# The first query tile's scores in two matmuls instead of three, the second plane's conversion on three engines, and rows moved in pieces

**Trace summary.** One profiled execution on the slowest core, in us unless ns is written; L12 is line 12 of the kernel. 1 busy time (PEld: TensorE's weight loads), 2 busy tenths in 40 slices (PEclk: granted clock), 3 DMA queues, 4 the chain that ended last, 5 costly groups with the idle time before them and its releaser, 6 DMA issues.

```text
span 1546.3 us, 26023 instructions
## 1 busy us (share of the span) xinstructions
PE 1518.0 (98%) x8368; PEld 1328.6 (86%) x8368; DVE 1242.4 (80%) x2820; ACT 1236.8 (80%) x2867; POOL 888.4 (57%) x1208
## 2 busy tenths in 40 slices
PE   6999999999999999999999999999999999999997
PEld 6888888888888888888888888888888877888886
DVE  6888878787878787878787878787777877888888
ACT  5877898889888988898888889888988976555553
POOL 2667655665566557555765665566656734444444
PEclk9999999999999999999999999999999999999999
DMA  8455555556554655464546555654656541111100
GB/s 289 86 89 89 86 121 89 90 89 116 95 94 92 118 97 89 89 117 89 90 89 121 95 97 89 122 89 89 110 110 130 103 126 41 42 41 55 41 15 27
DMA packets 458632, 144.83 MB, mean 94 GB/s; under 512 B 435456, under 2 KB 449792, under 8 KB 458496
## 3 DMA queue, kind: packets, MB, share of 16 engines
q1 hardware_dynamic: 458496, 143.18, 47.5%
HBM read 25.70 MB, written 8.39 MB: 22 GB/s over the span
## 4 chain that ended last, share of the span: by engine, by line
PE 83%; DVE 9%; ACT 4%; issue 2%; POOL 2%; DMA 1%; DVEq 0%; SPq 0%; ACTq 0%
PE ring L816 46%; PE ring L891 14%; PE out_ps L905 10%; PE ring L1468 7%; PE out_ps L1492 3%; DVE beats L1289 1%; ACT probs L536 1%; DVE probs L725 1%; POOL kept_lo L1096 1%; DVE pT_lo L712 1%; DVE kT_lo L697 1%; DVE hid L1282 1%; PE ring L1425 1%; ACT x_hat L1129 1%; PE ring L844 1%
## 5 line engine op out<-in xcount | busy, mean ns | idle before, releaser
L434 POOL TENSOR_SCALAR probs<-probs,row_inv 128x512 f32<-128x512 f32 (+3 forms) x512 | 265.0, 540 | 461.6 <-DVE row_inv L734 461.6
L440 POOL TENSOR_TENSOR half_lo<-probs,half_hi 128x512 f16<-128x512 f32 (+3 forms) x512 | 437.4, 887 | 23.9 <-DMA turned_lo<-half_lo 19.1
L536 ACT ACTIVATE probs<-probs,neg_max 128x512 f32<-128x512 f32 (+3 forms) x512 | 284.6, 556 | 147.7 <-DVE neg_max L731 147.4
L731 DVE CUSTOM_DVE_ANT_0 probs<-probs,key_rel 128x512 f32<-128x512 f32 (+3 forms) x512 | 247.6, 502 | 56.6 <-DVE probs L725 2.0
L725 DVE TENSOR_SCALAR probs<-ring 128x512 f32<-128x512 f32 (+1 forms) x384 | 229.1, 597 | 55.5 <-PE ring L816 46.3
L495 ACT CAST half_hi<-probs 128x512 f16<-128x512 f32 (+3 forms) x512 | 207.5, 458 | 3.2 <-DMA turned_hi<-half_hi 2.4
L501 ACT ACTIVATE pT_hi<-turned_hi 128x1664 fp32r<-128x1664 f16 x128 | 204.3, 1596 | 0.0
L1096 POOL TENSOR_TENSOR kept_lo<-hid,kept_hi 128x512 fp32r<-128x512 f32 x62 | 103.1, 1692 | 141.8 <-ACT kept_hi L1160 141.8
L816 PE MATMUL ring<-kT_hi,qT_hi 128*128 128x512 f32 (+3 forms) x512 | 167.3, 327 | 4.2 <-DVE kT_lo L697 4.2
L816 PE MATMUL ring<-kT_lo,qT_hi 128*128 128x512 f32 (+3 forms) x512 | 165.9, 324 | 0.0
L891 PE MATMUL ring<-pT_lo,v_hi 128*128 128x512 f32 (+3 forms) x512 | 165.5, 323 | 0.0
(11 more groups left out here) (168 smaller groups left out, 4159.7 us busy)
## 6 DMA issues: line engine op xcount, KB each, us to landing
xin<-x SPq DMA_DIRECT2D x8, 512.0 KB, 4.9
attn_T<-out_T SPq DMA_DIRECT2D x7, 512.0 KB, 3.9
x<-x SPq DMA_DIRECT2D x7, 512.0 KB, 4.1
attn_in<-attn_T SPq DMA_DIRECT2D x7, 512.0 KB, 5.0
out<-y_out SPq DMA_DIRECT2D x7, 512.0 KB, 2.9
wq_raw<-wqT SPq DMA_DIRECT2D x4, 512.0 KB, 9.7
wk_raw<-wkT SPq DMA_DIRECT2D x4, 512.0 KB, 10.3
wv_raw<-wvT SPq DMA_DIRECT2D x4, 512.0 KB, 10.8
```

The source lines that it names most:

```text
L434: pool.tensor_scalar(blk, blk, row_inv[:, n:n + 1], PROB_SCALE, ALU.mult, ALU.mult).then_inc(probs_ready, 1)
L440: pool.tensor_tensor(half[1][:, cols], probs[:, AREA[i]:AREA[i] + WIDTH[i]], half[0][:, cols], ALU.subtract).then_inc(half_lo_ready, 1)
L536: act.activation(blk, blk, ACT.Exp, bias=neg_max[:, i:i + 1], scale=-1.0, accum_out=row_sum[:, n:n + 1]).then_inc(exp_done, 1)
L731: dve.tensor_tensor_reduce(blk, blk, key_rel[:, S - WIDTH[i]:S], -SLOPE[h], 3e38, ALU.add, ALU.min, neg_max[:, i:i + 1]).then_inc(max_read ...
```

**Old kernel.**

| | before |
|---|---|
| median of 3 executions | 1546.85 us (1545.67 to 1547.02) |
| profiled execution, its own time | 1548.2 us |
| its span | 1546.3 us, mean granted TensorE clock 0.995 |
| busy share of the span | TensorE 98%, VectorE 80%, ScalarE 80%, GpSimd 57% |
| chain that ended last | TensorE 83%, VectorE 9%, ScalarE 4% |
| lo plane's key tile 0 converted on VectorE (128x512), median | 770 ns |
| a narrow maximum on VectorE (128x128), 700 to 711 us | 0.29 us |
| a narrow exponential on ScalarE (128x128), 700 to 711 us | 0.39 us |
| start of q's first matmul in two slots that follow each other | 700.14 and 709.52 us |
| end of k's lo part, start of the scores that read it | 704.51 and 705.76 us |

**Reference program.**

```python
def _L0_attn_ref(resid_pre, Wq, Wk, Wv, Wo):
    b, s, d = resid_pre.shape
    q = (resid_pre @ Wq.T).reshape(b, s, H, DH)
    k = (resid_pre @ Wk.T).reshape(b, s, H, DH)
    v = (resid_pre @ Wv.T).reshape(b, s, H, DH)
    scores = jnp.einsum('bqhd,bkhd->bhqk', q, k) / math.sqrt(DH)
    scores = jnp.clip(scores, -1024.0, 1024.0)
    scores = scores + _alibi_mask(H, s, s)[None]        # causal, and a slope per head
    attn = jax.nn.softmax(scores.astype(jnp.float32), axis=-1).astype(q.dtype)
    z = jnp.einsum('bhqk,bkhd->bqhd', attn, v)
    return jnp.einsum('bqhd,ohd->bqo', z, Wo.reshape(d, H, DH))
...
h = _layernorm(x, axis=-1) * (1 + ca) + sa
x = x + ga * _L0_attn_ref(h, L0_attn_Wq, L0_attn_Wk, L0_attn_Wv, L0_attn_Wo)
h = _layernorm(x, axis=-1) * (1 + cb) + sb
x = x + gb * _L0_ffn_ref(h, ...)                         # gate, up, 2 of 4 kept, down
```

**Change tried.** Query tile 0 has 128 keys and had three passes of 128 columns. Now k's two planes lie side by side in one tensor, and one matmul of q_hi with the first 128 keys of both planes (2 x 128 columns) writes two separate column ranges of a PSUM bank; a second matmul adds q_lo x k_hi to the first range. The two ranges have to be summed: ScalarE copies the second to SBUF, VectorE adds the first to it and clips the sum. Tile 0 moves from the bank of tile 2 to the bank of tile 1. The conversion of the lo plane is divided anew: in the first ten heads key tiles 0 and 1 on GpSimd and 2 and 3 on VectorE, later tile 0 on GpSimd and 1 to 3 on ScalarE, and for the last head all on VectorE. The next batch's x is loaded in four pieces over four slots instead of one, and the attention output is stored in two pieces, in two slots.

```diff
-BANKS = [[3], [2, 0], [1]]
-BANK_COLS = [(0, 512), (512, 1024), (1024, 1280)]
+BANKS = [[3], [2], [0, 1]]
+BANK_COLS = [(0, 512), (512, 896), (896, 1280)]
+NARROW = slice(0, P)
+NARROW_REST = slice(384, 384 + P)
-BLOCKS_DONE = [1, 3, 4]
+BLOCKS_DONE = [1, 2, 4]
...
+STORE_FROM = 6
+def stored_through(batches):
+    return 16 + 16 * KT * batches
...
-    kT = [at(f"kT_{s}", [P, S], F32R) for s in ("hi", "lo")]
+    kT_both = at("kT_hi", [P, 2, S], F32R)
+    kT = [kT_both[:, s, :] for s in range(2)]
...
+    LO_FIRST, LO_LATER, LO_LAST = (0, 0, 1, 1), (0, 2, 2, 2), (1, 1, 1, 1)
+    def lo_on(heads):
+        return LO_LAST if heads == HEADS else LO_FIRST if heads <= 10 else LO_LATER
+    def lo_tiles(heads, engine):
+        return [j for j in range(TT) if lo_on(heads)[j] == engine]
...
 # SyncE
-        def store_attention(b, src):
-            sp.wait_ge(out_taken, KT * (b + 2))
-            sp.dma_start(attn_T[b].rearrange("(k p) n -> p k n", p=P), src[:, :, :]).then_inc(out_T_free, 16)
+        def store_half(b, src, k):
+            sp.wait_ge(out_taken, KT * (b + 1) + k + 1)
+            sp.dma_start(attn_T[b, k * P:(k + 1) * P, :], src[:, k, :]).then_inc(out_T_free, 16)
-        def load_x(b):
+        def load_x(b, tiles):
             sp.wait_ge(hT_ready, KT * b)
-            sp.dma_start(xin[:, :, :], x[b % B].rearrange("(t p) d -> p t d", p=P)).then_inc(x_loaded, 16)
+            for t in tiles:
+                sp.dma_start(xin[:, t, :], x[b % B, t * P:(t + 1) * P, :]).then_inc(x_tile_loaded[t], 16)
...
+            if b < LAST:
+                if BEHIND <= h < BEHIND + TT:
+                    load_x(b + 1, [h - BEHIND])
+                if b > 0 and STORE_FROM <= h < STORE_FROM + KT:
+                    store_half(b - 1, out_T, h - STORE_FROM)
...
 # GpSimd
+        def pT_lo(heads):
+            if heads >= BEHIND:
+                pool.wait_ge(ring_filled, USE["z", heads - BEHIND] + 1)
+            for j in lo_tiles(heads, 0):
+                pool.tensor_scalar(pT[1][:, at_keys(j), :], turned[1][:, at_keys(j), :], 1.0 / PROB_SCALE, 1.0,
+                                   ALU.mult, ALU.mult).then_inc(pT_lo_ready[0], 1)
...
             if g > 0:
                 pool.wait_ge(turned_lo_landed, 16 * g)
+                pT_lo(g)
             for n, i in enumerate(BLOCK_ORDER):
...
 # ScalarE
-            if is_shared(heads):
-                act.wait_ge(turned_lo_landed, 16 * heads)
-                for j in range(1, TT):
-                    act.activation(pT[1][:, at_keys(j), :], turned[1][:, at_keys(j), :], ACT.Copy,
-                                   scale=1.0 / PROB_SCALE).then_inc(pT_lo_rest_ready, 1)
+            for n, j in enumerate(lo_tiles(heads, 2)):
+                if n == 0:
+                    act.wait_ge(turned_lo_landed, 16 * heads)
+                act.activation(pT[1][:, at_keys(j), :], turned[1][:, at_keys(j), :], ACT.Copy,
+                               scale=1.0 / PROB_SCALE).then_inc(pT_lo_ready[2], 1)
...
+            if g > 0:
+                act.wait_ge(half_lo_ready, g * TT)
+            act.wait_ge(ring_filled, USE["s", g, 2] + 1)
+            act.copy(probs[:, AREA[0]:AREA[0] + P], ring[USE["s", g, 2] % RING][:, NARROW_REST]).then_inc(narrow_copied, 1)
             for n, i in enumerate(BLOCK_ORDER):
...
 # VectorE
-            places = at_keys(0) if is_shared(heads) else slice(0, PLACES)
-            dve.tensor_scalar(pT[1][:, places, :], turned[1][:, places, :], 1.0 / PROB_SCALE, None,
-                              ALU.mult).then_inc(pT_lo_ready, 1)
+            for places in [slice(0, PLACES)] if heads == HEADS else [at_keys(j) for j in lo_tiles(heads, 1)]:
+                dve.tensor_scalar(pT[1][:, places, :], turned[1][:, places, :], 1.0 / PROB_SCALE, None,
+                                  ALU.mult).then_inc(pT_lo_ready[1], 1)
...
-                dve.tensor_scalar(probs[:, start:end], ring[USE[use] % RING][:, 0:end - start],
-                                  limit, -limit, ALU.min, ALU.max).then_inc(ring_freed, 1)
-                wait_alone(dve, ring_freed, USE[use] + 1)
+                bank = ring[USE[use] % RING]
+                if n == 2:
+                    blk = probs[:, start:start + P]
+                    dve.wait_ge(narrow_copied, g + 1)
+                    dve.tensor_scalar(probs[:, start + P:end], bank[:, P:end - start], limit, -limit, ALU.min, ALU.max)
+                    dve.tensor_tensor(blk, bank[:, NARROW], blk, ALU.add).then_inc(ring_freed, 1)
+                    dve.wait_ge(ring_freed, USE[use] + 1)
+                    dve.tensor_scalar(blk, blk, limit, -limit, ALU.min, ALU.max).then_inc(narrow_steps, 1)
+                    wait_alone(dve, narrow_steps, g + 1)
+                else:
+                    dve.tensor_scalar(probs[:, start:end], bank[:, 0:end - start],
+                                      limit, -limit, ALU.min, ALU.max).then_inc(ring_freed, 1)
+                    wait_alone(dve, ring_freed, USE[use] + 1)
...
 # TensorE
+                    if i == 0:
+                        both = bank[:, :].rearrange("p (a n) -> p a n", n=P)[:, 0:4:3, :]
+                        pe.matmul(both, qT[0][:, rows], kT_both[:, :, 0:P], start=True, stop=False)
+                        mm = pe.matmul(bank[:, NARROW], qT[1][:, rows], kT[0][:, 0:P], start=False, stop=True)
+                        continue
...
             for j in range(TT):
-                if j > 0 and is_shared(g + 1):
-                    pe.wait_ge(pT_lo_rest_ready, (TT - 1) * shared_through(g) + j)
+                if j == 0 or g + 1 < HEADS:
+                    pe.wait_ge(pT_lo_ready[lo_on(g + 1)[j]], LO_DONE[g + 1, j])
```

More of the change, by code:

```diff
@@ L240, in attention_phase @@
     x_loaded = sem("x_loaded")
+    x_tile_loaded = [sem(f"x_tile_loaded{t}") for t in range(TT)]
     stats_steps = sem("stats_steps")
@@ L251, in attention_phase @@
     max_ready = sem("max_ready")
+    narrow_steps = sem("narrow_steps")
+    narrow_copied = sem("narrow_copied")
     exp_done = sem("exp_done")
@@ L259, in attention_phase @@
     pT_hi_ready = sem("pT_hi_ready")
-    pT_lo_ready = sem("pT_lo_ready")
-    pT_lo_rest_ready = sem("pT_lo_rest_ready")
+    pT_lo_ready = [sem("pT_lo_gpsimd"), sem("pT_lo_vector"), sem("pT_lo_scalar")]
     out_summed = sem("out_summed")
@@ L279, in attention_phase @@
     GATE_STEPS_FROM = 10
[L283 to L291, removed]
+    LO_FIRST, LO_LATER, LO_LAST = (0, 0, 1, 1), (0, 2, 2, 2), (1, 1, 1, 1)
+    def lo_on(heads):
+        return LO_LAST if heads == HEADS else LO_FIRST if heads <= 10 else LO_LATER
+    LO_DONE, so_far = {}, [0, 0, 0]
+    for heads in range(1, HEADS + 1):
+        if heads == HEADS:
+            so_far[1] += 1
+        for j, engine in enumerate(lo_on(heads)):
+            if heads < HEADS:
+                so_far[engine] += 1
+            LO_DONE[heads, j] = so_far[engine]
+    def lo_tiles(heads, engine):
+        return [j for j in range(TT) if lo_on(heads)[j] == engine]
     def at_keys(j):
@@ L355, in turn_probs @@
             if g > 0:
-                sp.wait_ge(pT_lo_ready, g)
-                if is_shared(g):
-                    sp.wait_ge(pT_lo_rest_ready, (TT - 1) * shared_through(g))
+                for engine in set(lo_on(g)):
+                    sp.wait_ge(pT_lo_ready[engine], LO_DONE[g, lo_tiles(g, engine)[-1]])
             sp.wait_ge(half_lo_ready, g * TT + TT)
@@ L362, in store_attention @@
         def store_attention(b, src):
-            sp.wait_ge(out_taken, KT * (b + 2))
-            sp.dma_start(attn_T[b].rearrange("(k p) n -> p k n", p=P), src[:, :, :]).then_inc(out_T_free, 16)
-        def load_x(b):
+            for k in range(KT):
+                store_half(b, src, k)
+        def store_half(b, src, k):
+            sp.wait_ge(out_taken, KT * (b + 1) + k + 1)
+            sp.dma_start(attn_T[b, k * P:(k + 1) * P, :], src[:, k, :]).then_inc(out_T_free, 16)
+        def load_x(b, tiles):
             sp.wait_ge(hT_ready, KT * b)
-            sp.dma_start(xin[:, :, :], x[b % B].rearrange("(t p) d -> p t d", p=P)).then_inc(x_loaded, 16)
+            for t in tiles:
+                sp.dma_start(xin[:, t, :], x[b % B, t * P:(t + 1) * P, :]).then_inc(x_tile_loaded[t], 16)
         for g in range(HEADS):
             b, h = divmod(g, H)
[L373 to L379, removed]
+            if b < LAST:
[3 more added lines that the diff above has]
+                    store_half(b - 1, out_T, h - STORE_FROM)
+            elif h == BEHIND:
+                store_attention(b - 1, out_T)
+                load_x(b + 1, [0, 1])
+            elif h == BEHIND + 1:
+                load_x(b + 1, [2, 3])
+                sp.wait_ge(out_T_free, stored_through(LAST))
+                sp.dma_start(h_full[:, :, :], attn_T[0].rearrange("(k p) n -> p k n", p=P)).then_inc(attn_loaded, 16)
             if GATE_UP_FROM <= g < GATE_UP_FROM + 4:
@@ L514, in take_out @@
             act.wait_ge(out_summed, b + 1)
```

(25 more changed lines are left out.)

**Forecast.** TensorE was taken to bound the attention part. From 1546.85 us, minus 14.7 (matmuls saved), minus 2 (early VectorE relief), plus 1.5 (loss in heads with extra ScalarE work): about 1531.5 us, 1522 to 1544 in 8 of 10 cases.

**Effect.** Change in run time: +2.8%.

| | before | after |
|---|---|---|
| median | 1546.26 us (4 executions) | 1588.12 us (4 executions, 1587.71 to 1590.39) |
| ratio | | 1.0276, 95% interval 1.0263 to 1.0289 |
| span of the profiled execution | 1546.3 us | 1586.2 us, granted TensorE clock 0.996 |

A forecast was written before the change was run, and what follows sets the result against it.

The forecast's parts named there:

- one matmul costs 0.115 us in a full stream: Query tiles 0 and 1 on TensorE: six matmuls from 706.97 to 707.66, each 0.115 us, priced per matmul, not per column.
- 128 such savings give 14.7 us: TensorE, attention part: five matmuls instead of six in each of 128 heads, 0.115 us each, saves 14.7 us.
- the added work on ScalarE, VectorE and GpSimd fits, since all three stay under 9.3 us a head: Each head: ScalarE's 0.3 us copy fits 1.03 us of waiting, GpSimd's conversion 3.5 us; VectorE loses a 0.77 us conversion.
- k's parts, ready 1.2 us early, would take a delay of 0.35 us: Hand-over to k: tile 0's maximum and k's two parts come some 0.35 us later; the parts stood ready about 1.2 us early.
- GpSimd can take 512 columns for nothing: GpSimd takes the 512-column conversion; it waits 371.9 us in 106 heads, 3.5 us each, and stays under 9.3 us.
- the first ten heads would return 2 us: At 50 to 200 us, where TensorE loses about 8 us, VectorE's relief returns perhaps 2 us.
- the longer chain could become the period: Way to end slower: VectorE's narrow clip through ScalarE's exponentials to k, 9.45 us instead of 9.38, 1556 us; slower 0.11.

**Why the prediction was wrong.**

The main cause: the sum of tile 0's two halves. These narrow steps, the copy on ScalarE and the addition and second clip on VectorE, cost 25.9 us: with the lo plane converted as before and the rest of the change kept the kernel took 1569.82 us, and with these steps left out as well 1543.94 us. They stand ahead of tile 0's maximum and exponential, in the hand-over of a head between VectorE and ScalarE, and VectorE had been only 0.43 us a head ahead of TensorE. The new conversion on GpSimd adds 18.3 us to that (1569.82 to 1588.12 us), but with the pieces only 4.9 us where tile 0's scores are made as before (1551.17 us against 1546.26). The two do not add up: 23.6 us for the new scores and 4.9 us for the conversion singly, 41.9 together.

**That one matmul costs 0.115 us in a full stream**, whatever its columns, was a little high. With the narrow steps left out five matmuls took 0.60 us where six had taken 0.69, and a head in a full stream 9.27 us where it had taken 9.37 to 9.38: 0.1 us. The price is not quite one per matmul: of the six, the three of 128 columns took 0.28 us and the three of 256 columns 0.41 us.

**That 128 such savings give 14.7 us** was wrong. This step took TensorE's full busy time, 400 of 400 us, to mean that the others had room. With the narrow steps in place, a third matmul put back changed nothing (1568.99 against 1569.82 us). With them left out, the saved matmul, the new bank and the pieces gave 2.2 us together: tile 0's place in the last bank makes VectorE wait for its exponential, 23.7 us in 105 heads where it had been 0.5. The busy time could not show it: after the change it still read 396 of 400 us, with 5% fewer matmuls.

**That the added work on ScalarE, VectorE and GpSimd fits, since all three stay under 9.3 us a head,** was the step that failed. It added a copy of 0.3 us to ScalarE's busy time and compared with ScalarE's wait of 1.03 us a head for maxima, and with 3.5 us for GpSimd. But these waits are hand-overs inside the loop: ScalarE waits for a maximum that VectorE has just made, and the maximum is what came later. They hardly shrank when work was added (109.6 us in 106 heads before, 101.0 us in 103 after; GpSimd 371.9 and 347.2). The conversion of 0.77 us that VectorE lost was no relief either: its wait for ScalarE's v, ahead of which the conversion had stood, grew from 1.0 to 75.1 us, 0.78 us in each of 96 heads. The one wait that was room to spare was VectorE's for TensorE's scores, 45.3 us in 106 heads, or 0.43 us a head; after the change it is 1.0 us in all.

**That k's parts, ready 1.2 us early, would take a delay of 0.35 us** looked at the wrong reserve and had the delay too small. Tile 0's maximum began 2.77 us behind the head's first clip before and 4.07 us after (medians), 1.3 us later; with the narrow steps left out and the old conversion it was 3.34 us, so 0.57 us came without them, with the tile's place in the last bank. Weight loads did come to wait for k's lo part, but only 15.9 us in all. The changed kernel has a loop that closes sooner than k: VectorE takes its work in order, and its next clip stands behind v's lo part, which waits for ScalarE's v, which follows tile 0's exponential. The reserve there was the 0.43 us. In one head, from the first clip to the reciprocal behind the exponentials, VectorE took 4.01 us before and 5.03 us after. Of that, 0.52 us are a slower maximum over 512 columns, which the prediction had not priced at all. The other 0.50 us are some 0.33 us of narrow steps and 0.18 us of the new bank.

**That GpSimd can take 512 columns for nothing** missed when it runs, not how long. Its conversion of 0.63 us stands ahead of the subtractions of `half_lo`, and these then run over VectorE's 512-column maximum: from 0.736 to 1.049 us in the mean of later heads. With the subtractions of the two small tiles cut to one column from the second head on, and all else kept, the maximum was back at 0.763 us and the kernel at 1565.33 us, 22.8 us less. The slower maximum is shown; that it is all of the 22.8 us is not, as GpSimd's own row got shorter as well.

**That the first ten heads would return 2 us** had the wrong sign: the first ten heads took 6.6 us more, the first 16 heads 9.2. Early on VectorE also makes the weights' lo planes, and its row is the period: 10.53 us a head before, 11.37 after. The new scores of tile 0 lengthened it (to 11.03 us with the old conversion), and what it was relieved of gave no time back: instead of one conversion of 1664 columns it makes two of 256 and 128. The rows, 50 to 130 us, before and then after:

```profile
L712 DVE TENSOR_SCALAR pT_lo<-turned_lo 128x1664 fp32r<-128x1664 f16 x8 | 11.2, 1402 | 0.0
```

```profile
L759 DVE TENSOR_SCALAR pT_lo<-turned_lo 128x128 fp32r<-128x128 f16 x7 | 8.3, 1183 | 0.0
...
L759 DVE TENSOR_SCALAR pT_lo<-turned_lo 128x256 fp32r<-128x256 f16 x7 | 3.9, 558 | 0.0
```

A quarter of the columns takes 1183 + 558 = 1741 ns instead of 1402. Both forms meet GpSimd's subtraction of 512 columns: the 1664 columns ended 0.88 us behind its end, the last 128 columns 0.08 us behind its end, so that most of their 1.18 us is waiting for it. With tile 0's scores made as before and this conversion kept, these heads took 10.86 us, 0.33 us above the kernel before: that is this difference.

**That the longer chain could become the period** was named as the way to lose, at 9.45 us a head and 1556 us. The kind of chain was right, through VectorE and ScalarE, though it was looked for at k, and the size was too small: later heads took 9.73 us in the mean, and the first 16 a further 9.2 us, which it left out.

What stays open: which of the nearly equal loops binds in which head. Evicting v earlier on ScalarE took VectorE's wait for it from 75.1 to 7.1 us and gained 4.5 us only; most later heads then took 9.44 to 9.47 us, and a loop through GpSimd's conversion and subtraction, the transposing DMA and ScalarE's copy may be what held them, which is not shown. The copy, the addition and the second clip were left out only together. The pieces in which rows are moved were not tried alone; together with the 2x128 matmul and the new bank they stayed 2.2 us below the kernel before.

**What to carry to other kernels.**

Before work is moved off an engine that is full, ask how far ahead of it the others run: look for the wait that ends on the full engine (here VectorE's for scores, 0.43 us a head), and hold every delay against that, not against an engine's idle total, whose waits for each other only move with the work. Work taken off an engine gives nothing back if a wait for another engine stands right behind it. Splitting a sum so that another engine must add it up puts that engine's steps, with a wait between each two, into the hand-over of a head. And moving work to an idle engine changes when its next instructions run: look at what they will then overlap.

**What the runs showed of the hardware.**

A VectorE instruction with few columns can take longer than one with many: between 50 and 130 us of the changed kernel the conversion of 128 columns took 1183 ns in the mean, and the one of 256 columns just ahead of it 558 ns. The shorter one began just behind the start of GpSimd's subtraction of two SBUF operands and ended 0.08 us behind its end, head after head. The maximum over 512 columns went from 0.69 us to 1.21 us when it began inside such a subtraction. VectorE's clips and evictions that read PSUM kept their 0.68 to 0.69 us beside the same subtraction. The Trainium skill, "SBUF — State Buffer", section "Who interferes with whom", says that VectorE and GpSimd share a pair of SBUF ports under an exclusive lock, which a VectorE instruction with two SBUF inputs needs when GpSimd reads SBUF, and that the one that comes second blocks. The trace agrees for the maximum, which reads `probs` and `key_rel`: in the changed kernel, maxima that began with 0.34, 0.50 and 0.66 us of a subtraction left took 0.89, 1.04 and 1.20 us: each ended 0.54 to 0.55 us behind the subtraction's end. For the conversion, which has one SBUF input, the runs show the 0.08 us above and no more.
